# Pair attention on eight cores: four heads weighed in 32-column tiles, denominators from key sums, a projection behind the weighing, and orders written as tables

## The chip, the cores and the metric

The kernel runs on all 8 cores of one Trainium2 chip, each with 4 of the 32 sequences, with no traffic between cores. Time is device microseconds of the slowest core for the whole program. PE is TensorE (matrix products into 8 PSUM banks), DVE is VectorE, ACT is ScalarE, POOL is GpSimd (it can't read PSUM), SP issues the transfers.

## The reference

Each sequence is 256 tokens of 128 numbers. Six layers with residuals follow each other: a gated feed-forward layer, a one-head attention, the feed-forward layer again, a ternary linear layer, a 16-head attention with heads of 64, and the ternary layer again. Everything is float32.

```python
x = x + 0.5 * _L0_ffn_ref(_layernorm(x), ...)
x = x + _L0_attn_ref(_layernorm(x), ...)
x = x + 0.5 * _L0_ffn_ref(_layernorm(x), ...)
x = x + 0.5 * _L1_ffn_ref(_layernorm(x), ...)
x = x + _L1_attn_ref(_layernorm(x), ...)
x = x + 0.5 * _L1_ffn_ref(_layernorm(x), ...)
# inside _L1_attn_ref, H, D = 16, 64:
qkv = x @ W_qkv + b_qkv                      # 128 -> 3 * 1024
k = k + pos_enc[None, :, None, :]
scores = jnp.einsum('bqhd,bkhd->bhqk', q, k) / scale
attn = jax.nn.softmax(scores, axis=-1)
out = jnp.einsum('bhqk,bkhd->bqhd', attn, v)
return out.reshape(b, s, H * D) @ W_out + b_out
```

## The kernel before

**Stages.** The first five layers are called A to E here (feed-forward, small attention, feed-forward, ternary, and the layer norm that splits its result into a rounded part `x_hi` and a rest `x_lo`). They run for sequences 0 to 3 side by side and fill roughly the first quarter of the time; those of the later sequences lie between the first pairs of the big attention. Then comes the pair loop: 32 pairs of heads (8 a sequence, `Pair(n)`), and after each sequence its last ternary layer, with the store.

**Setup of the values.** W_v and W_out are multiplied head by head into one 128-column matrix (`vo_turn_pe`, `vo_pe`, L370 and L391, with ACT and DVE splitting the products into `wvo_hi` and `wvo_lo`). The values of a head are thus 128 columns wide and already projected. The first four pieces of W_qkv are split by ACT (L344) and by DVE or POOL (L351). W_qkv (1.5 MB) is the last transfer that `setup_sync` issues, behind W_out.

**A pair in the loop.** PE projects keys and queries (L1210 to L1212, three products of rounded parts). ACT, DVE and POOL split them into `halves_of`; SP sends them with four DMAs into the places `qk_parts` (the steps cross and place). PE makes row maxima of both heads, one after the other in bank 2 (L1228), DVE reduces them (L1429), PE turns the maxima (L1237), and ACT copies them into a row of the operand (L1376, two copies). Then the scores with their maxima taken off (L1252, L1253, banks 4 and 5), exponentials on ACT (L1348), and the weighing (L1274): for each head and each half of the queries two fp32 matmuls, the exponentials being the weights and 129 columns of values the moving side; column 129 holds ones and gives the denominators. DVE inverts them (L1410), and adds the divided even head to x (L1416). The odd head is divided by ACT (L1368) and collected by POOL in `odd_sum` (L1481); L1404 adds that once a sequence. The values come in 8 parts a sequence of three 512-column products (L1300 to L1302), copied by ACT (L1357).

**The order.** Each engine executes its own list in order and waits on semaphores. The lists come from a planner in the kernel: it simulates all chains with written durations, four times over, and takes the best plan. It places the splitting copies of W_qkv where it expects the load to have come (22.0 us in `LOADED`).

## Time and profile before

| | us |
|---|---|
| median of 3 runs | 242.32 (242.13 to 245.45) |
| the profiled execution, slowest core | 240.9 |
| all cores in it | 237.0 to 240.9 |
| PE busy | 220.4 (92%) |
| DVE, ACT, POOL busy | 155.5, 149.0, 81.0 |

The profiled execution's span is 1.4 us under the median. Busy counts a matmul from its start to its modelled end; matmuls that follow each other overlap, so a cost in a stream is read from start to start. The granted clock is a share of 2.4 GHz.

### The profile page before, as it was taken

The numbers are of one execution on the slowest core, as the hardware profiler recorded it, in microseconds if no ns is written. First come the engines' busy times: TensorE is split into PE (matmuls) and PEld (weight loads), VectorE is DVE, ScalarE is ACT, GpSimd is POOL, SyncE is SP. The second block draws the span as 40 slices with busy tenths as digits, with TensorE's granted clock in tenths as the row PEclk, the third lists the DMA queues.
The fourth block names the chain that finished last, engine by engine and source line by source line (L and its number), as shares of the span: only waits on it lengthen the run. The fifth ranks groups of instructions, "written<-read, shape, count | busy, mean of one in ns | idle before, by whom it ended". The sixth has DMA issues, their size and how long they took to land.

```text
span 240.9 us, 6690 instructions; the slowest of 8 cores (237.0 to 240.9 us)
## 1 busy us (share of the span) xinstructions
PE 220.4 (92%) x1636; PEld 203.2 (84%) x1636; DVE 155.5 (65%) x479; ACT 149.0 (62%) x376; POOL 81.0 (34%) x135
## 2 busy tenths in 40 slices
PE   6668698999989999999989999999999999999972
PEld 6557686978979989999979999999999999999871
DVE  4684576667876676667786565577755668655533
ACT  4434465555657777775845767767677676776530
POOL 4643244033634234253233212324223321432211
PEclk9999799999999999999999999999999999999999
DMA  5893000000499687555775473675777659665000
GB/s 132 76 236 137 3 1 0 4 0 0 88 230 217 143 192 177 142 133 131 173 171 132 128 172 103 156 192 121 176 175 168 164 136 211 166 165 134 5 0 23
DMA packets 18572, 29.60 MB, mean 123 GB/s; under 512 B 2510, under 2 KB 14312, under 8 KB 18408
## 3 DMA queue, kind: packets, MB, share of 16 engines
q1 hardware_dynamic: 18388, 29.12, 50.7%
q8 instruction: 15, 0.25, 0.4%
q14 instruction: 21, 0.17, 0.2%
q10 hardware_dynamic: 148, 0.07, 0.2%
HBM read 3.49 MB, written 0.52 MB: 17 GB/s over the span
## 4 chain that ended last, share of the span: by engine, by line
PE 74%; DMA 8%; issue 5%; SPq 4%; ACT 3%; DVE 3%; POOL 0%; DVEq 0%; ACTq 0%; POOLq 0%
PE bank L1274 23%; PE bank L1228 7%; DMA w_raw<-in_L_attn_W_qkv 7%; PE bank L1252 7%; PE bank L1253 6%; PE bank L1300 3%; PE bank L1301 3%; PE bank L1210 3%; PE bank L1302 3%; PE bank L1211 3%; PE bank L1212 3%; DMA qk_parts<-halves_of 2%; PE bank L1237 1%; PE bank L391 1%; PE bank L614 1%
## 5 line engine op out<-in xcount | busy, mean ns | idle before, releaser
L1274 PE MATMUL bank<-v,w_raw 128*128 128x129 f32 x512 | 68.5, 278 | 1.8 <-ACT w_raw L1348 0.6
L1429 DVE TENSOR_REDUCE nm<-bank 128x2 fp32r<-128x512 f32 x64 | 44.1, 689 | 33.6 <-PE bank L1228 33.0
L1274 PEld LDWEIGHTS bank<-v,w_raw 128*128 128x128 f32 x512 | 62.1, 191 | 3.8 <-issue 3.1
L1348 ACT ACTIVATE w_raw<-bank 128x512 f32<-128x512 f32 x64 | 37.7, 596 | 9.6 <-PE bank L1253 9.6
L1481 POOL TENSOR_TENSOR odd_sum<-o_odd,odd_sum 128x256 f32<-128x256 f32 x24 | 17.5, 728 | 55.7 <-ACT o_odd L1368 55.7
L1463 POOL TENSOR_TENSOR halves_of<-k_sum,halves_of 128x256 fp32r<-128x256 f32 x32 | 23.5, 736 | 36.8 <-ACT halves_of L1387 36.4
L1252 PE MATMUL bank<-qk_parts 128*128 128x256 f32 x128 | 34.5, 294 | 0.8 <-ACT qk_parts L1376 0.8
L1253 PE MATMUL bank<-qk_parts 128*128 128x256 f32 x128 | 32.9, 281 | 0.0
L1376 ACT CAST qk_parts<-bank 1x256 fp32r<-1x256 f32 x64 | 23.2, 363 | 13.2 <-PE bank L1237 12.2
L1228 PE MATMUL bank<-qk_parts 128*128 128x256 f32 x128 | 27.8, 299 | 1.4 <-ACT qk_parts L1376 1.0
L1416 DVE SCALAR_TENSOR_TENSOR x<-bank,rden,x 128x128 f32<-128x128 f32 x72 | 22.0, 347 | 6.2 <-DVE rden L1410 6.1
L1252 PEld LDWEIGHTS bank<-qk_parts 128*128 128x128 f32 x128 | 24.2, 189 | 1.2 <-issue 0.9
L1393 ACT ACTIVATE halves_of<-bank,bqkv 128x256 fp32r<-128x256 f32 x32 | 15.2, 475 | 15.7 <-PE bank L1212 15.6
L1228 PEld LDWEIGHTS bank<-qk_parts 128*128 128x128 f32 x128 | 19.6, 189 | 5.9 <-issue 5.1
L1253 PEld LDWEIGHTS bank<-qk_parts 128*128 128x128 f32 x128 | 24.3, 190 | 0.1
L1357 ACT COPY v<-bank 128x512 f32<-128x512 f32 x32 | 18.6, 582 | 6.0 <-PE bank L1302 5.7
L1210 PE MATMUL bank<-x_hi,wqk_hi 128*128 128x256 f32 x64 | 20.3, 317 | 0.4 <-DVE x_lo L782 0.4
L1368 ACT ACTIVATE o_odd<-bank,rden 128x128 f32<-128x128 f32 x56 | 17.1, 355 | 2.9 <-DVE rden L1410 2.9
L461 POOL TENSOR_TENSOR rstd<-var_eps,minus_half 128x2 f32<-128x2 f32 x24 | 17.4, 726 | 3.6
L1211 PE MATMUL bank<-x_lo,wqk_hi 128*128 128x256 f32 x64 | 18.0, 281 | 0.0
L1212 PE MATMUL bank<-x_hi,wqk_lo 128*128 128x256 f32 x64 | 17.9, 280 | 0.0
L1410 DVE RECIPROCAL rden<-bank 128x2 f32<-128x2 f32 x64 | 10.7, 167 | 10.4 <-PE bank L1274 8.2
(145 smaller groups left out, 417.0 us busy)
## 6 DMA issues: line engine op xcount, KB each, us to landing
qk_parts<-halves_of SPq DMA_DIRECT2D x64, 256.0 KB, 3.8
qk_parts<-halves_of SPq DMA_DIRECT2D x64, 128.0 KB, 2.5
w_raw<-in_L_attn_W_qkv SPq DMA_DIRECT2D x1, 1536.0 KB, 16.2
wout<-in_L_attn_W_out SPq DMA_DIRECT2D x1, 512.0 KB
out<-x SPq DMA_DIRECT2D x4, 128.0 KB, 3.2
x<-in_x SPq DMA_DIRECT2D x1, 384.0 KB, 5.1
w_raw<-in_L_attn_w_qkv SPq DMA_DIRECT2D x1, 192.0 KB, 4.2
x<-in_x SPq DMA_DIRECT2D x1, 128.0 KB, 2.0
```

Source lines behind the costliest of these rows:

```text
L1210: eng.matmul(out, wqk_hi[:, z, cols], x_hi[:, t.b, :], start=True, stop=False)
L1211: eng.matmul(out, wqk_hi[:, z, cols], x_lo[:, t.b, :], start=False, stop=False)
L1212: eng.matmul(out, wqk_lo[:, z, cols], x_hi[:, t.b, :], start=False, stop=True).then_inc(q["k_ready"] if z else q["q_ready"], 1)
L1228: mm = eng.matmul(halves(MAX_BANK, S)[:, j, :], q_twice[:, par, t.at, j * P:(j + 1) * P], k_parts[:, par, t.at, :], start=True, stop=True)
L1252: eng.matmul(out, k_parts[:, par, t.at, keys], q_twice[:, par, t.at, :], start=True, stop=False)
L1253: mm = eng.matmul(out, k_ones[:, par, t.at, keys], q_rest[:, par, t.at, :], start=False, stop=True)
L1274: mm = eng.matmul(o_head(t, par)[:, j, :], p1[:, t.slot, par, c, j * P:(j + 1) * P], v1[:, c, 2 * t.pr + par, :], start=(c == 0), stop=(c ...
L1348: eng.activation(p1[:, t.slot, par, :, :], halves(S_BANK[par], S), ACT.Exp, scale=ATTN1_SCALE).then_inc(q["exp_ready"], 1)
L1376: eng.copy(q_rest[row:row + 1, par, t.at, :], banks[MAX_BANK][row:row + 1, 0:S]).then_inc(q["mT_copied"], 1)
L1416: eng.scalar_tensor_tensor(out=x[:, t.b, j, :], in0=o_head(t, par)[:, j, 0:C], scalar=rden1[:, t.slot, par, j:j + 1], in1=x[:, t.b, j, :], ...
L1429: eng.tensor_reduce(nm1[:, t.slot, :, M_ROW[par]], halves(MAX_BANK, S), AX_X, ALU.max, negate=True).then_inc(q["max_ready"], 1)
L1463: eng.tensor_tensor(k_lo[:, t.at], k_sum[:, t.slot, :], k_hi[:, t.at].bitcast(F32), ALU.subtract).then_inc(q["k_lo_ready"], 1)
```

## The change

1. **Values not projected.** The product of W_v and W_out is gone with its steps. W_qkv is split whole (6 pieces), and values have 64 columns a head: G is 2 in place of 4, and a part of 512 columns holds 8 heads, so 4 parts a sequence.
2. **Weighing by quads.** `Quad(m)` is four heads, two pairs. In `weigh(t, f)` the weights are now 32 columns of the values, the moving side is 256 queries of exponentials, and each of the four heads writes 32 partitions of PSUM, which puts it in another 32-column tile of the array; f is which half of the 64 value columns. The result stands turned: value columns in partitions.
3. **Denominators.** POOL adds the two key halves of each head's exponentials (`key_sums`); PE multiplies them with ones, in the same four tiles (`denominators`; for the last quad the second pair is summed by PE itself). DVE turns the sums in 32x32 blocks, inverts 8 columns, turns them back spread over 32 rows (`share1`), and multiplies the weighed heads (`o_T`).
4. **A projection.** `project_out`: for each query half two fp32 matmuls of 128 columns with rows of W_out in the order of the tiles; DVE adds the result to x. ACT's divisions and POOL's collecting are gone. W_out's bias is added by POOL once a sequence. W_out is loaded last, in 8 DMAs, the biases' values in 2 of their own, W_qkv before them.
5. **Banks and slots.** The second head's maxima go to bank 4, that of the first scores; exponentials have 4 slots in place of 2.
6. **Orders as tables.** The planner is gone; `ORDER` names each engine's steps: A0 to E3 the layers, n0 to n31 the pairs, m0 to m15 the quads, b0 to b3 the sequences.

```diff
-PG = PAIRS // G
-VW = C + 1
+QUADS = H // 4
-G = 4
+G = 2
...
+    n13.max0 n17.queries n13.max1 n19.keys b1.values3 n13.turn m5.den n18.queries n13.scores0 n14.max0 m4.project
...
+            sp.dma_start(w1_raw[:, 0:3 * HD], W_qkv1[:, :]).then_inc(u["attn1_w_loaded"], 16)
...
+            for g, f in ((g, f) for g in range(4) for f in range(2)):
+                sp.dma_start(wout[g * Q4:(g + 1) * Q4, f * QUADS:(f + 1) * QUADS, :],
+                             head_rows[g, :, f]).then_inc(u["attn1_b_loaded"], 16)
...
                 else:
-                    eng.wait_ge(q["max_ready"], 2 * t.n + 1)
+                    eng.wait_ge(q["exp_ready"], 2 * t.n - 1)
...
-                for j in range(J):
-                    for c in range(J):
-                        mm = eng.matmul(o_head(t, par)[:, j, :], p1[:, t.slot, par, c, j * P:(j + 1) * P],
-                                        v1[:, c, 2 * t.pr + par, :], start=(c == 0), stop=(c == J - 1))
+                if f == 0:
+                    eng.wait_ge(q["exp_ready"], 4 * (t.m + 1))
+                    eng.wait_ge(q["v_copied"], t.b * VG + J * (t.i // (QUADS // G) + 1))
+                    wait(eng, q["o_ready"], 2 * t.m)
+                for c in range(J):
+                    for g in range(4):
+                        head = 4 * t.i + g
+                        mm = eng.matmul(o_bank(t, f)[tile_rows(g), :], v1[:, c, head, f * Q4:(f + 1) * Q4],
+                                        p1[:, t.pairs[g // 2].exp_at, g % 2, c, :], start=(c == 0), stop=(c == J - 1))
...
+                    for g in range(4):
+                        mm = eng.matmul(out[tile_rows(g), :], ones[:, 0:Q4], key_sums[:, t.slot, g, :], start=True, stop=True)
...
+                for j in range(J):
+                    for f in range(2):
+                        mm = eng.matmul(out_bank(t)[:, j, :], o_T[:, t.slot, f, j * P:(j + 1) * P],
+                                        wout[:, f * QUADS + t.i, :], start=(f == 0), stop=(f == 1))
...
+                if step == "turned":
+                    eng.wait_ge(q["den_ready"], t.m + 1)
+                    wait(eng, q["inverted"], t.m)
+                    eng.transpose(den_turned[:, :], den_bank(t)).then_inc(q["den_turned"], 1)
+                elif step == "inverse":
+                    eng.wait_ge(q["den_turned"], t.m + 1)
+                    wait(eng, q["share_ready"], t.m)
+                    eng.reciprocal(inverse[:, :], den_turned[:, 0:S:Q4]).then_inc(q["inverted"], 1)
+                elif step == "share":
+                    eng.wait_ge(q["inverted"], t.m + 1)
+                    wait(eng, q["o_ready"], 2 * (t.m - 1))
+                    eng.transpose(share1[:, t.slot, :], inverse[:, :].unsqueeze(2).to_broadcast([P, S // Q4, Q4])
+                                  ).then_inc(q["share_ready"], 1)
+                elif step in ("o0", "o1"):
+                    f = int(step[-1])
+                    eng.wait_ge(q["share_ready"], t.m + 1)
+                    eng.wait_ge(q["pv_ready"], 2 * t.m + (1 + f if t.last else 2))
+                    wait(eng, q["out_ready"], t.m - 1)
+                    eng.tensor_tensor(o_T[:, t.slot, f, :], o_bank(t, f), share1[:, t.slot, :],
+                                      ALU.mult).then_inc(q["o_ready"], 1)
+                elif step == "add":
+                    eng.wait_ge(q["out_ready"], t.m + 1)
+                    wait(eng, q["x_added"], t.m)
+                    eng.wait_ge(s_e["bias_added"], t.b + 1)
+                    eng.tensor_tensor(x[:, t.b], x[:, t.b], out_bank(t), ALU.add).then_inc(q["x_added"], 1)
...
+                elif step in ("sum0", "sum1"):
+                    par = int(step[-1])
+                    eng.wait_ge(q["exp_ready"], 2 * t.n + par + 1)
+                    wait(eng, q["den_ready"], t.n // 2 - 1)
+                    eng.tensor_tensor(key_sums[:, t.n // 2 % 2, 2 * (t.n % 2) + par, :], p1[:, t.exp_at, par, 0, :],
+                                      p1[:, t.exp_at, par, 1, :], ALU.add).then_inc(q["summed"], 1)
```

**PE in the middle of the loop.** Before, a stretch in which weighings (L1274) stand between maxima, scores and projections, with a values part (L1300 to L1302):

```order
L1300 MATMUL bank<-wvo_hi,x_hi 128x512
L1301 MATMUL bank<-wvo_lo,x_hi 128x512
L1302 MATMUL bank<-wvo_hi,x_lo 128x512
L1228 MATMUL bank<-qk_parts 128x256 x2
L1274 MATMUL bank<-v,w_raw 128x129 x4
L1210 MATMUL bank<-x_hi,wqk_hi 128x256
L1211 MATMUL bank<-x_lo,wqk_hi 128x256
L1212 MATMUL bank<-x_hi,wqk_lo 128x256
L1228 MATMUL bank<-qk_parts 128x256 x2
```

A head's weighing, four calls of 129 columns, stands between the maxima of the two heads. After, the end of a pair's two maxima (L933), the quad's denominators (L988) and weighings (L972), the turn of the maxima (L942) and the first scores:

```order
L933 MATMUL bank<-qk_parts 128x256 x4
L957 MATMUL bank<-qk_parts 128x256
L958 MATMUL bank<-qk_parts 128x256
L957 MATMUL bank<-qk_parts 128x256
L958 MATMUL bank<-qk_parts 128x256
L988 MATMUL bank<-key_sums,ones 32x256 x4
L972 MATMUL bank<-w_raw,v 32x256 x8
L942 MATMUL bank<-ident_r,nm 66x128 x2
L972 MATMUL bank<-w_raw,v 32x256 x8
```

The tiled work, rows with 32 output partitions, now lies behind the second maxima and before and after the turn, in every second pair; in all there are 35 such stretches in PE's list.

**ACT in the start.** Before, the first splitting copy of W_qkv (L344) stands behind the copies of the small attention's first queries and values (L645, L648), ahead of layer A of the last sequence (L541, L544) and of the small attention's first exponentials (L652):

```order
L549 ACTIVATE work<-bank 128x256
L648 COPY work<-bank 128x256
L344 CAST wqk_hi<-w_raw 128x512
L541 ACTIVATE work<-bank 128x256
L544 ACTIVATE work<-work 128x256
L423 COPY bqkv<-bank 128x24
L344 CAST wqk_hi<-w_raw 128x512
L652 ACTIVATE work,den<-bank,nmax 128x256 x2
```

After, the same copy (L476) stands behind the exponentials (L703) of the first two sequences:

```order
L699 COPY work<-bank 128x256
L703 ACTIVATE work,den<-bank,nmax 128x256 x2
L699 COPY work<-bank 128x256
L691 COPY xT<-bank 128x2x128
L703 ACTIVATE work,den<-bank,nmax 128x256 x2
L476 CAST w_hi<-w_raw 128x512
L707 COPY work<-bank 128x512
L476 CAST w_hi<-w_raw 128x512
```

The first piece has moved behind four exponentials and their copies, and the pieces are spread further apart.

## Rows read from the trace of the kernel before

**Rows 1.** Page, granted clock of TensorE in 40 slices of the span:

```profile
PEclk9999799999999999999999999999999999999999
```

**Rows 2.** Stretches: us, busy PE, PEld, DVE, ACT, POOL (instructions), clock, DMA, GB/s:

```profile
0.00:60.00 60.00, 49.08 (x300) 42.36 (x300) 37.67 (x136) 29.37 (x78) 22.68 (x47) 0.97 0.27 59
60.00:232.00 172.00, 167.23 (x1307) 157.38 (x1306) 114.16 (x330) 118.98 (x297) 57.13 (x86) 1.00 0.63 151
```

**Rows 3.** Groups: line, engine, shapes, count | busy us, mean ns | idle before:

```profile
L1274 PE MATMUL bank<-v,w_raw 128*128 128x129 f32 x512 | 68.5, 278 | 1.8 <-ACT w_raw L1348 0.6 <-DVE x L1416 0.5 <-ACT o_odd L1368 0.4
...
L1429 DVE TENSOR_REDUCE nm<-bank 128x2 fp32r<-128x512 f32 x64 | 44.1, 689 | 33.6 <-PE bank L1228 33.0
...
L1416 DVE SCALAR_TENSOR_TENSOR x<-bank,rden,x 128x128 f32<-128x128 f32 x72 | 22.0, 347 | 6.2 <-DVE rden L1410 6.1
...
L1481 POOL TENSOR_TENSOR odd_sum<-o_odd,odd_sum 128x256 f32<-128x256 f32 x24 | 17.5, 728 | 55.7 <-ACT o_odd L1368 55.7
...
L680 DVE TENSOR_TENSOR x<-x,bank 128x256 f32<-128x256 f32 x4 | 1.6, 411 | 0.9 <-PE bank L632 0.9
```

**Rows 4.** Timeline of PE in the loop: start us, length us, instructions:

```profile
129.36 2.00 PE L1274 MATMUL bank<-v,w_raw 128*128 128x129 f32 x16
131.11 0.48 PE L1228 MATMUL bank<-qk_parts 128*128 128x256 f32 x2
131.43 0.39 PE L1300 MATMUL bank<-wvo_hi,x_hi 128*128 128x512 f32 x1
...
132.12 1.05 PE L1274 MATMUL bank<-v,w_raw 128*128 128x129 f32 x8
```

**Rows 5.** Timeline of PE about the 64-row products of L391:

```profile
45.90 0.64 PE L532 MATMUL bank<-wT,work 128*128 128x128 f32 x4
46.37 1.06 PE L625 MATMUL bank<-work 128*128 128x128 f32 x8
47.36 1.16 PE L391 MATMUL bank<-wout,v 64*128 64x128 f32 x8
48.45 0.44 PE L698 MATMUL bank<-ident,x 128*128 128x128 f32 x2
48.72 1.03 PE L632 MATMUL bank<-work 128*128 128x256 f32 x4
49.59 0.61 PE L606 MATMUL bank<-wT,xT 128*128 128x128 f32 x4
```

**Rows 6.** Stretches about W_qkv's arrival, and the ACT instruction that waited for it:

```profile
22.00:25.00 3.00, 1.15 (x6) 0.66 (x4) 0.41 (x1) 0.00 (x0) 0.00 (x0) 1.00 0.11 45
25.00:28.00 3.00, 1.89 (x9) 1.92 (x10) 2.22 (x7) 2.73 (x9) 0.27 (x1) 0.62 0.01 3
...
25.06 0.62 ACT L344 CAST wqk_hi<-w_raw 128x512 fp32r<-128x512 f32 x1 [3.35 <-DMA w_raw<-in_L_attn_W_qkv]
```

**Rows 7.** Chain that ended last, in the start: start us, share us, work:

```profile
35.19 0.60 PE bank L370 x4
...
37.09 1.08 PE bank L391 x8
...
57.27 1.08 PE bank L391 x8
```

**Rows 8.** Chain that ended last, in the end:

```profile
229.46 0.13 PE bank L1237 x2
...
230.09 0.24 issue
...
231.20 0.61 ACT w_raw L1348
231.81 0.28 issue
...
233.32 0.18 DVE rden L1410
...
235.52 0.14 DVE stats L1423
```

More of the change, by code:

```diff
@@ L79, in __init__ @@
         self.at = n % SLOTS
+        self.exp_at = n % EXP_SLOTS
     def back(self, lag):
@@ L846, in misc_before @@
-        def misc_before(t, place):
-            at = [use[:2] for use in MISC_USES].index((t.pr, place)) + len(MISC_USES) * t.b
-            for before in range(at - 1, -1, -1):
-                b, k = divmod(before, len(MISC_USES))
-                _, _, what, part, back = MISC_USES[k]
-                if in_misc(what, b - back):
-                    return what, part, b - back
-            return None
-        STAGE = dict(zip(("keys", "queries", "sums", "split keys", "split queries", "rest of keys",
-                          "rest of queries", "cross", "place", "maxima 0", "maxima 1", "turn maxima", "turned maxima",
-                          "scores 0", "scores 1", "exp 0", "exp 1", "weigh even",
-                          "weigh odd", "even", "odd", "divide odd", "add odd"), STAGES))
@@ L1154, in macaron_kernel @@
-        best, first = None, order
-        for _ in range(PLANS):
-            end, starts = latest(plan(first))
-            if best is None or end < best[0]:
-                best = end, {name: list(steps) for name, steps in chain_steps.items()}
-            first = lambda s, starts=starts: starts[s, place[s]]
-        chain_steps.update(best[1])
-        warm = {}
-        at, seen = 0.0, False
-        for k, (begin, s, layer, step, us) in enumerate(chain_steps["pe"]):
-            seen = seen or (s >= LOOP and step == "maxima 0")
-            if k and not seen and begin - at > WARM_GAP:
-                warm[k] = int((begin - at - WARM_GAP) * WARM_SHARE / 0.11)
-            at = begin + us
@@ L1199, in attn1_pe, with values_heads @@
+        def values_heads(part):
+            g, j = divmod(part, J)
+            return j, slice(g * HG, (g + 1) * HG)
         def attn1_pe(eng):
@@ L1336, in attn1_pe, with quad, batch @@
-            return part
+                elif step in ("scores0", "scores1"):
+                    scores(t, int(step[-1]))
+            def quad(step, t):
+                if step in ("weigh0", "weigh1"):
+                    weigh(t, int(step[-1]))
+                elif step == "den":
+                    denominators(t)
+                elif step == "project":
+                    project_out(t)
+            def batch(step, b):
+                if step[:6] == "values":
+                    values(b, int(step[-1]))
+                elif step == "turn":
+                    tern_turn(b)
+                elif step == "project":
+                    tern_project(b)
@@ L1338, in wait_halves_placed @@
+            return dict(n=pair, m=quad, b=batch)
         def wait_halves_placed(eng, t):
@@ L1466, in attn1_pool, with pair @@
+            return dict(n=pair, m=quad, b=batch)
         def attn1_pool(eng):
-            def part(name, t):
-                if name == "rest of keys":
+            def pair(step, t):
+                if step == "rest":
                     if t.n == 0:
```

999 lines of the change are left out of this document (378 added, 621 removed).

## Prediction

> **What bounds the kernel now.** I began with the page's slices, PE's granted clock is 9 tenths or more everywhere but in one slice, about 27 us in [rows 1]. Next the table of stretches: from 60 to 232 us PE is busy 167.2 of 172 us, ACT 119.0, DVE 114.2 and POOL 57.1 [rows 2]. So the pair loop is bound by TensorE, and a change there is worth what it takes off the sum of PE's starts, not what it takes off another engine. The first 60 us are different: PE has 49.1 us busy, and waits decide.
>
> Then the groups by line. The dearest is the weighing, L1274: 64 heads x 4 calls are 256 matmuls, yet 512 records stand there, so an fp32 matmul is two records of one matmul, one behind the other [rows 3]. "Busy" counts overlapping latencies, so I read costs from start to start: 16 records of the weighing go from 129.36 to 131.11 us, 109 ns each; one values part (three records of 512 columns) goes from 131.43 to 132.12 us, 0.69 us [rows 4].
>
> **PE work in the loop that goes.** All 512 weighing records: 512 x 0.109 = 55.8 us. Values have 64 columns a head in place of 128, so 4 parts a sequence in place of 8: 16 x 0.69 = 11.0 us. Together 66.8 us.
>
> **PE work that comes.** Three things:
> 1. The projection: 16 quads x 4 fp32 matmuls of 128 columns, 128 records. The like of it is L532, 4 records from 45.90 to 46.37 us, 0.117 each; in a stream 0.112 [rows 5]. 14.4 us.
> 2. Weighing and denominators in 32-column tiles: 16 calls for weighing and 4 for the denominators in each quad, two records each, and 4 more in the last: 644 records of 256 columns. What one costs alone is seen at L632: 4 records of 256 columns from 48.72 to 49.59 us, 0.217 each, say 0.215 [rows 5]. What four in different column tiles cost, no row shows. Bounds: nothing overlaps, 0.215 a record, 138.5 us; all four overlap, 0.054, 34.8 us. The diff writes them tile 0, 1, 2, 3, then the next keys, so each neighbouring call is in another tile. I take 0.060, four together with a tenth for the start of each bundle: 38.6 us.
> 3. Going in and out of the tiles. PE's order has 35 stretches of weighing or denominators between full-width work. The nearest row is L391, whose matmuls take 64 rows of the array: L625's 8 records before it take 0.99 us where 8 x 0.112 is 0.90, L391's 8 take 1.09, and the two records of L698 after it take 0.27 where 0.22 is usual; 0.33 us too much in all [rows 5]. Its weights are 128 columns wide, here 32, so I take 0.30: 10.5 us. Below, 4 us if most fall where PE waits anyway; above, 12 us.
>
> The Trainium skill ("TensorEngine Tiling (Array Packing)", Key Properties) says that changing the tiling mode drains the engine; the gaps about L391 agree.
>
> Loop: -66.8 + 14.4 + 38.6 + 10.5 = -3.3 us.
>
> **The other engines in the loop.** None becomes the bound by its sum. DVE: 4.5 updates of 347 ns and 4 reciprocals of 0.17 us a quad go, 2.2 us [rows 3, 8]. Two multiplications and one addition of 128x256 out of PSUM come, 411 ns each by L680; one small reciprocal; and two transposes that no row shows, which I put between 0.3 and 0.69 us (the 128x512 reduce), 0.42 taken: again 2.2 us [rows 3]. ACT only loses work, the divisions of odd heads and 16 copies. POOL loses 28 additions and gains 64 key sums, by the same 728 ns: +26 us, to some 83 of 170 [rows 2, 3]. Its key sums are late work; behind them stand the key rests, which the placing DMA needs, four pairs ahead. DVE waits in order for the denominators and for both weighings; behind them stand the reductions, for which PE waits. That cover is the stretch between a pair's second maxima and its turn.
>
> **The start.** Two gains. First, ACT stands before its first splitting copy of W_qkv for 3.35 us, until 25.06 us, with the first layers' work queued behind it; in 22 to 25 us PE is busy 1.15 us of 3, and in the next 3 its clock is 0.62 [rows 6]. In the new ACT order that copy comes behind the exponentials of B0 and B1, and the load is issued four DMAs earlier, with 0.64 MB less ahead of it. Worth 3.3 us, and some 1 us of clock. Second, the product of W_v and W_out falls away: three of its four groups stand on the chain with 1.08 us, and one turn with 0.60 [rows 7]: 3.8 us. That is 8.1; the new loads (8 for wout, all needed before the biases) and two more pieces to split may return some. I take -7, with 3 and 9.5 as bounds.
>
> **The end.** Now from the end of the last pair's first exponential (231.81 us) the path goes by weighing, reciprocal and two updates to the statistics at 235.52 us [rows 8]. Counted from the second exponential's end, 232.3, that is 3.2 us. New: hop 0.28, denominators 0.65, both weighings 1.7, hop 0.25, second multiplication 0.42, hop 0.25, projection 0.9, hop 0.25, addition 0.42: 5.2 us. +2, bounds +1 and +4.
>
> **Sum.** -3.3 - 7 + 2 = -8.3 on 240.9 us of the profiled execution, 232.6. The median of the runs shown is 1.4 above it, so **234.0 us**.
>
> **Rivals.**
> A, half overlap, and slower. If matmuls start strictly in their order, the second record of a call waits for the first (same tile, 0.215), and the next tile's first record waits behind it. Then two run at a time, 0.1075 a record: 69.2 us in place of 38.6. That is +22.3 in all, 264.6 us. For it speaks the count of two records a call, one behind the other [rows 3, 4]; against it, that full-width records follow each other without a gap, so one can stand ready behind a running one. The point that decides: the change breaks even at 0.073 us a record (2.9 side by side), and is 2% slower from 0.080. The Trainium skill ("TensorE: Matmul & The Clock Gate", Part 3, The mechanism) states that matmuls are monotone in start and end, strictly in order; that is this rival's rule, and no run here shows it yet. The same part gives 3.07 times for four row tiles; as an estimate by that page, 0.070 a record, the sum would be 240.5.
> B, the change doesn't do what it says: no overlap, 0.215 a record, +92, about 334 us. For it, only that no row shows tiles side by side.
> C, a new wait. Second maxima now go to bank 4, which the first exponential must leave, and the first scores need that bank's reduction. Round that bank: scores 0.5, hop 0.28, exponential 0.60, maxima 0.24, hop 0.24, reduction 0.69, turn 0.13, hop 0.24, first copy 0.4: 3.3 us [rows 3, 8], against a pair's 5.1 (167.2 / 32 less 0.1): it fits, with 1.8 to spare. DVE in order behind the denominators' steps could eat that. At 0.3 us a pair it costs 9.6: 243.6 us.
>
> **How the numbers follow.** Four side by side, without a wait of that size, 0.68: 223 to 243 us, nine parts in ten under 237.5. C, 0.13: 238 to 252. A, 0.14: 258 to 272. B, 0.02. Faster than 223, 0.03 (a drained switch that hides behind waits, a better start). The range 223 to 252 leaves out A, B and the last. A measurement of this kernel can tell about 2%, 4.8 us, from no change. Faster: 0.60 + 0.03 = 0.63; within: 0.08 + 0.10 = 0.18; slower: 0.03 + 0.14 + 0.02 = 0.19.
>
> **What would show it.** Starts of the tiled records: 32 of a quad's weighing in 1.9 us (right), 3.4 (A), 6.9 (B). The gap before and after each tiled stretch, 0.1 each side. The loop's first maxima 6 to 7 us earlier than before, ACT without a stand of 3 us near 22, PE's clock at 1.00 from 25 to 28. PE's idle in the loop still under 6 us; if it is 15, C. From the last exponential to the last statistics 5.2 us. I am wrong above all if a record of the tiles takes more than 0.065.

## The result, and the profile after

| | before | after |
|---|---|---|
| median, us | 242.22 (242.06 to 245.45, 4 runs) | 225.4 (225.03 to 226.02, 4 runs) |
| profiled execution, slowest core | 240.9 | 222.5 |
| first maxima of the pair loop start | 68.5 | 59.9 |
| first maxima to last scores | 162.6 | 149.0 |
| last scores to the end | 9.8 | 13.5 |

The ratio is 0.9316, with an interval of 0.9292 to 0.934: 16.8 us less, twice the 8.3 forecast. In some executions of these kernels the cores of one die ran at a lower granted clock (0.80 to 0.92) and took longer; the times and ratios here leave them out. The three stretches of the table make up the difference of the two spans: 8.6 us at the start, 13.6 in the loop, and 3.7 given back at the end. The profiled execution of after lies 2.9 us under its median, that of before 1.3, so the spans differ by 18.4 us where the medians differ by 16.8.

The table is of the slowest core of each kernel. In these two executions the loop takes the same on all eight cores (162.6 to 162.8 us before, 149.0 to 149.1 after), while the start differs from core to core: the first maxima lie between 64.6 and 68.5 us before and between 57.0 and 59.9 after. By the median of the eight cores the start gained 7.5 us (66.3 to 58.8) in place of 8.6. A difference of 1 us at the start is thus not clear of noise.

The page of the profile after, its busy times and the granted clock:

```profile
PE 208.6 (94%) x1808; PEld 168.4 (76%) x1808; DVE 157.6 (71%) x432; ACT 123.5 (56%) x300; POOL 108.3 (49%) x173
...
PEclk9999999999999999999999999999999999999999
```

The dip of [rows 1] is gone. TensorE is still the bound. ACT is busy 25 us less and POOL 27 more; whether ACT's relief has a part in PE's shorter waits, no run separates. The costliest groups (line, engine, operation, shapes, count, busy us and mean ns, idle before):

```profile
L1204 POOL TENSOR_TENSOR key_sums<-w_raw 128x256 f32<-128x256 f32 x62 | 44.8, 732 | 43.5 <-ACT w_raw L1090 42.5
...
L972 PE MATMUL bank<-w_raw,v 128*32 128x256 f32 x512 | 33.7, 383 | 0.0
```

The weighing has again 512 records, now of 256 columns in place of 129, and half the busy time of [rows 3]. PE waited for nobody ahead of one. The same stretch of the loop as in the order shown above, on PE's timeline (start us, length us, instructions):

```profile
149.75 0.47 PE L933 MATMUL bank<-qk_parts 128*128 128x256 f32 x2
150.15 0.64 PE L988 MATMUL bank<-key_sums,ones 128*32 128x256 f32 x8
150.61 1.05 PE L972 MATMUL bank<-w_raw,v 128*32 128x256 f32 x16
151.59 0.33 PE L942 MATMUL bank<-ident_r,nm 128*66 128x128 f32 x2
151.85 1.07 PE L972 MATMUL bank<-w_raw,v 128*32 128x256 f32 x16
152.85 0.38 PE L957 MATMUL bank<-qk_parts 128*128 128x256 f32 x1
```

The 8 denominators take 0.46 us from start to start, 0.057 each. The 16 weighings behind them take 0.98 us with the way out, 0.055 to 0.061 each. The single records show it finer: they start in bundles of four within 20 ns (150.153, 150.159, 150.166, 150.173), and the next bundle comes 216 ns later. So a record costs 0.054 us, and the last bundle of a stretch holds PE for about 0.33 us in place of 0.216, which is the way out.

The stretches that answer to [rows 6], where ACT stood for W_qkv:

```profile
22.00:25.00 3.00, 2.82 (x20) 2.46 (x20) 2.43 (x9) 1.22 (x4) 0.79 (x2) 1.00 0.01 3
25.00:28.00 3.00, 2.95 (x17) 2.34 (x16) 2.83 (x13) 2.00 (x8) 0.97 (x2) 1.00 0.03 5
```

PE is busy 2.82 of 3 us, where it had 1.15, at full clock. ACT's first splitting copy starts at 29.9 us without a wait, and the first keys at 51.7 us where they stood at 60.4.

[Rows 6] were read on core 7, the slowest. In the same execution of the kernel before, five of the eight cores came to the copy when W_qkv was there already; the stand of ACT was 3.35 us on core 7, 1.98 and 1.38 on two others. On core 4 (ACT's timeline, then the stretch):

```profile
22.23 0.62 ACT L344 CAST wqk_hi<-w_raw 128x512 fp32r<-128x512 f32 x1
```

```profile
22.00:25.00 3.00, 3.00 (x20) 2.50 (x19) 2.89 (x8) 2.77 (x9) 0.02 (x2) 1.00 0.04 8
```

No wait stands behind the copy's row, and PE is busy all 3 us. Core 4's first keys stood at 56.6 us, and on core 4 of the changed kernel at 49.1: 7.5 us earlier, with no stand on either side.

The end, which answers to [rows 8] (timeline of all engines, some lines left out):

```profile
209.35 1.08 ACT L1090 ACTIVATE w_raw<-bank 128x512 f32<-128x512 f32 x2 [1.06 <-PE bank L958]
...
211.33 0.41 PE L997 MATMUL bank<-key_sums,ones 128*32 128x256 f32 x2 [0.81 <-DVE x L1177]
...
212.59 0.45 DVE L1156 STREAM_TRANSPOSE den_turned<-bank 128x256 f32<-128x256 f32 x1 [1.62 <-PE bank L994]
...
213.59 0.45 DVE L1164 STREAM_TRANSPOSE share<-inverse 128x256 f32<-128x256 f32 x1 [0.17 <-DVE inverse L1160]
...
214.28 0.42 DVE L1171 TENSOR_TENSOR o_T<-bank,share 128x256 f32<-128x256 f32 x1 [0.24 <-PE bank L972]
214.89 0.42 DVE L1171 TENSOR_TENSOR o_T<-bank,share 128x256 f32<-128x256 f32 x1 [0.19 <-issue]
...
215.46 1.13 PE L1010 MATMUL bank<-wout,o_T 128*128 128x128 f32 x8 [0.69 <-DVE o_T L1171]
...
216.84 0.42 DVE L1177 TENSOR_TENSOR x<-x,bank 128x256 f32<-128x256 f32 x1 [1.00 <-PE bank L1010]
217.36 0.49 DVE L1183 BATCH_NORM_STATS2 stats<-x 128x6 f32<-128x128 f32 x2
```

From the end of the last exponential (210.43) to the first of the last statistics (217.36) it is 6.9 us. The forecast had 5.2, and the kernel before 3.2.

### The profile page after: what moved, and what is told of

It is laid out like the page before. It is cut to its first block, busy times and chain, and to the rows that moved or that the text cites. A ratio compares the mean times of both kernels' runs of the same rounds, so it can differ in the third digit from the quotient of the medians.

```text
span 222.4 us, 7019 instructions; the slowest of 8 cores (219.6 to 222.5 us)
## 1 busy us (share of the span) xinstructions
PE 208.6 (94%) x1808; PEld 168.4 (76%) x1808; DVE 157.6 (71%) x432; ACT 123.5 (56%) x300; POOL 108.3 (49%) x173
## 4 chain that ended last, share of the span: by engine, by line
PE 73%; DVE 12%; issue 8%; DMA 2%; POOL 1%; ACT 1%; DVEq 1%; SPq 0%; ACTq 0%; POOLq 0%
PE bank L972 12%; PE bank L957 8%; PE bank L933 7%; PE bank L1010 7%; PE bank L958 6%; PE bank L913 4%; PE bank L988 3%; PE bank L914 3%; PE bank L915 3%; PE bank L942 3%; PE bank L1027 2%; DMA w_raw<-in_L_ffn_W_v 2%; PE bank L546 2%; PE bank L581 2%; PE bank L1028 2%
## 5 line engine op out<-in xcount | busy, mean ns | idle before, releaser
L1204 POOL TENSOR_TENSOR key_sums<-w_raw 128x256 f32<-128x256 f32 x62 | 44.8, 732 | 43.5 <-ACT w_raw L1090 42.5
L972 PE MATMUL bank<-w_raw,v 128*32 128x256 f32 x512 | 33.7, 383 | 0.0
L933 PE MATMUL bank<-qk_parts 128*128 128x256 f32 x128 | 27.3, 298 | 0.2 <-ACT w_raw L1090 0.2
L972 PEld LDWEIGHTS bank<-w_raw,v 128*32 128x32 f32 x512 | 15.2, 109 | 9.3 <-issue 0.2
L527 POOL TENSOR_SCALAR var_eps<-moments 128x2 f32<-128x2 f32 x24 | 5.6, 232 | 32.8 <-DVE moments L522 32.6
L933 PEld LDWEIGHTS bank<-qk_parts 128*128 128x128 f32 x128 | 19.4, 189 | 2.6 <-issue 1.4
L913 PE MATMUL bank<-x_hi,w_hi 128*128 128x256 f32 x64 | 19.4, 303 | 1.1 <-DVE x_lo L825 1.1
L1148 DVE SCALAR_TENSOR_TENSOR k_sum<-bank,bqkv,pos 128x256 f32<-128x256 f32 x32 | 15.2, 474 | 5.0 <-PE bank L915 3.7
L1010 PE MATMUL bank<-wout,o_T 128*128 128x128 f32 x128 | 17.6, 280 | 0.8 <-DVE o_T L1171 0.7
L1138 DVE SCALAR_TENSOR_TENSOR halves_of<-bank,bqkv,halves_of 128x256 fp32r<-128x256 f32 x32 | 15.1, 473 | 4.4 <-ACT halves_of L1111 4.2
L914 PE MATMUL bank<-x_lo,w_hi 128*128 128x256 f32 x64 | 18.0, 280 | 0.0
L915 PE MATMUL bank<-x_hi,w_lo 128*128 128x256 f32 x64 | 17.9, 280 | 0.0
```

The costliest lines, as they stand in the source:

```text
L913: eng.matmul(out, w1_hi[:, z, cols], x_hi[:, t.b, :], start=True, stop=False)
L914: eng.matmul(out, w1_hi[:, z, cols], x_lo[:, t.b, :], start=False, stop=False)
L915: eng.matmul(out, w1_lo[:, z, cols], x_hi[:, t.b, :], start=False, stop=True).then_inc(q["k_ready"] if z else q["q_ready"], 1)
L933: mm = eng.matmul(halves(MAX_BANK[par], S)[:, j, :], q_twice[:, par, t.at, j * P:(j + 1) * P], k_parts[:, par, t.at, :], start=True, stop= ...
L972: mm = eng.matmul(o_bank(t, f)[tile_rows(g), :], v1[:, c, head, f * Q4:(f + 1) * Q4], p1[:, t.pairs[g // 2].exp_at, g % 2, c, :], start=(c ...
L1010: mm = eng.matmul(out_bank(t)[:, j, :], o_T[:, t.slot, f, j * P:(j + 1) * P], wout[:, f * QUADS + t.i, :], start=(f == 0), stop=(f == 1))
```

## The experiments

Line numbers in their rows are those of the kernel run and differ by a few from after's. Ratios are against the kernel before on the same chip; the changed kernel has 0.9316. A `...` in a diff marks lines left out.

### Are the tiles really side by side, and what sets their rate?

**tile_series.** The four matmuls of a bundle go to one tile, one behind the other, instead of to four:

```diff
-                for c in range(J):
-                    for g in range(4):
+                for g in range(4):
+                    for c in range(J):
```

> The changed kernel with one loop nest turned: the two key halves of a head are weighed one behind the other, so that four records in a row go to the same 32-column tile before the next tile's come. Theory 1 (each tile has its own short line, in which one record can stand ready behind a running one, and only the third blocks what comes behind it): a tile's third record stops the row until its second starts, so the tiles overlap only in part; 32 records of a quad take about 2 x (3 x 0.43 + 0.86) = 4.3 us in place of 1.73, and the kernel is 35 to 41 us slower, 260 to 267. Theory 2 (any number of records can pass each other, tiles are wholly independent): no change, 225. Theory 3 (strict order of starts) would have given pairs at a time already in the changed kernel, which its trace excludes.

Measured: 225.9 us, ratio 0.9364 (0.9315 to 0.9414), which overlaps the changed kernel's interval. The same stretch of the loop:

```profile
150.62 1.08 PE L972 MATMUL bank<-w_raw,v 128*32 128x256 f32 x16
151.63 0.34 PE L942 MATMUL bank<-ident_r,nm 128*66 128x128 f32 x2
```

16 records take 1.01 us where they took 0.98, and the loop 149.9 us in place of 149.0, on every core: theory 2, but for 0.9 us. The first four records still start within 33 ns (150.616 to 150.649), though one tile takes only one at a time (the next run) and the fourth tile's first record is now the thirteenth in order. So records of another tile pass those that wait for their own. What the Trainium skill states ("TensorE: Matmul & The Clock Gate", Part 3, The mechanism), that matmuls are monotone in start and end, would have made two at a time of the calls of the changed kernel and little more than one of these; the traces don't agree with it for matmuls in different column tiles.

**two_tiles.** The same number of matmuls, aimed at two tiles (heads 2 and 3 overwrite heads 0 and 1):

```diff
-                        mm = eng.matmul(o_bank(t, f)[tile_rows(g), :], ..., start=(c == 0), stop=(c == J - 1))
+                        mm = eng.matmul(o_bank(t, f)[tile_rows(g % 2), :], ..., start=True, stop=True)
```

> The changed kernel with its weighings (L972) aimed at two of the four column tiles: heads 2 and 3 of a quad write the partitions of heads 0 and 1 (their results are lost), and no accumulation over the key halves. As many matmuls of the same shape in the same order. Theory 1 (each tile takes 0.216 us for one of its records of 256 columns, and only tiles beside each other overlap): the 496 weighing records of the loop cost 0.108 us apiece in place of 0.054, 32 records of a quad last 3.5 us in place of 1.7, and the kernel comes to 225.4 + 26.8 = 252, some us less where the longer stretches cover waits (247 to 253). Theory 2 (the rate of 0.054 is that of starting small matmuls, whatever the tile): no change, 225 to 226.

Measured: 250.43 us, ratio 1.0365 (1.0327 to 1.0403), 25 us above the changed kernel. A quad whose two halves stand together:

```profile
151.91 3.62 PE L972 MATMUL bank<-w_raw,v 128*32 128x256 f32 x32
155.47 0.33 PE L942 MATMUL bank<-ident_r,nm 128*66 128x128 f32 x2
```

32 records from 151.91 to 155.47, less the way out, are 0.108 us each. In the loop all weighing records cost 54.5 us where they cost 29.3: twice the rate with twice the tiles. Theory 1 holds, and this is also the price of the forecast's rival A, for the weighings alone.

### What does it cost to go into the tiles and out?

**more_stretches.** A matmul of 32 output columns and 8 moving columns ahead of each projection from pair 12 on, 40 in all, 37 stretches more:

```diff
+                if t.n >= 12:
+                    eng.matmul(banks[K_BANK if z else Q_BANK][0:Q4, S:S + 8], ones[:, 0:Q4], ident[:, 0:8],
+                               start=True, stop=True)
```

> The changed kernel with one more matmul (32 columns wide, 8 queries of the identity, its result read by nobody) ahead of each projection of keys and of queries from pair 12 on: 40 more calls, and 72 tiled stretches in place of 35. Theory 1 (a stretch costs 0.3 us net, its own two records 0.1): 37 x 0.3 + 40 x 0.1 = 15 us slower, about 240. Theory 2 (hidden in waits): under 5 us slower, 226 to 230.

Measured: 232.8 us, ratio 0.964 (0.9594 to 0.9686), between the two theories. The loop takes 158.0 us in place of 149.0 on every core, so 0.24 us a stretch, the two small records with it (the median rose by 7.4 us, which gives 0.20). The forecast's 0.30 was taken from a way into and out of 64 rows [rows 5]; it is near this from above.

**merged.** The opposite: the second half of the weighing right behind the first, 23 stretches in place of 35 (one place of PE's table shown):

```diff
-    n4.max1 n8.queries m1.weigh0 n4.turn m1.den n9.queries n4.scores0 n5.max0 n4.scores1 n10.keys n5.max1
-    n10.queries m1.weigh1 n5.turn
+    n4.max1 n8.queries m1.weigh0 m1.weigh1 n4.turn m1.den n9.queries n4.scores0 n5.max0 n4.scores1 n10.keys n5.max1
+    n10.queries n5.turn
```

> The changed kernel with the second weighing of each quad moved in PE's table to stand right behind the first: 23 tiled stretches in place of 35, the work is the same. Theory 1 (a stretch costs about 0.3 us of PE's stream, net): 12 x 0.3 = 3.6 us faster, 221 to 222, less what the turn of the maxima loses by standing 0.9 us later behind both weighings in most quads. Theory 2 (the switches hide in waits that PE has there anyway, and the second weighing covers the copies of the turned maxima): no gain, and up to 0.4 us a quad lost where the first scores now wait for those copies: 226 to 232.

Measured: 233.1 us, ratio 0.9664 (0.9617 to 0.971), 8 us slower: theory 2 in its direction, and 1 us beyond its range. The weighing itself became cheaper, 27.7 us for the loop's records in place of 29.3. But PE now waits (line, waited for: us in total, times, longest):

```profile
PE bank L958 <- ACT qk_parts L1099: 7.1, 9, 1.0
PE bank L943 <- DVE nm L1135: 2.6, 4, 0.7
```

In the changed kernel from 60 us on these two kinds are 0.9 us together:

```profile
PE bank L942 <- DVE nm L1134: 0.6, 2, 0.4
PE bank L957 <- ACT qk_parts L1098: 0.3, 1, 0.3
```

The half weighing between the maxima and their turn, or between the turn and the scores, is the cover of DVE's reduction and ACT's copy. A stretch is dear at 0.24 us and here worth more as a cover.

**fewer_end.** The denominators of quads 0, 5, 11 and 14 were moved to the second half of the weighing (31 stretches), and the last denominators to bank 1:

```diff
-    n13.turn m5.den n18.queries n13.scores0 n14.max0 m4.project n14.max1 m5.weigh1
+    n13.turn n18.queries n13.scores0 n14.max0 m4.project n14.max1 m5.den m5.weigh1
...
-            return banks[MISC if t.m < EARLY_QUADS else LATE_BANK][:, 0:S]
+            return banks[K_BANK if t.last else MISC if t.m < EARLY_QUADS else LATE_BANK][:, 0:S]
```

> The changed kernel with two edits meant to gain: the denominators of quads 0, 5, 11 and 14 stand right ahead of the second half of the weighing (31 tiled stretches in place of 35), and the last quad's denominators go to the free bank 1, so that they needn't wait for the quad before to be added (PE stood 0.8 us there). Theory 1 (a stretch costs about 0.25 us net, and the last wait lies on the path of the end): 225.4 - 1.0 - 0.8 = 223.6. Theory 2 (denominators between other work cover a wait, as the weighings do): gain of the end alone or nothing, 224.6 to 225.5.

Measured: 227.87 us, ratio 0.9426 (0.9374 to 0.9479): slower, a miss of both theories. The loop grew from 149.0 to 152.7 us, while the stretch behind it shrank from 13.5 to 12.75. Even 0.45 us of denominators covered waits, and more is lost than their stretch cost:

```profile
PE bank L943 <- DVE nm L1139: 2.6, 5, 1.4
...
PE bank L934 <- ACT w_raw L1095: 1.1, 3, 0.7
```

**end_bank.** The second edit of fewer_end alone, the last denominators in bank 1 (with a wait for the last key sums of that bank, and the projection waiting for the addition before it):

```diff
+                elif t.last:
+                    eng.wait_ge(q["k_sum_ready"], 32)
```

> The changed kernel with the last quad's denominators in bank 1, which the keys no longer need, in place of bank 7, so that they don't wait for the addition of the quad before (PE stood 0.8 us there); no other order changes. In the kernel before this one, which had this edit too, the stretch from the last scores to the end had shrunk from 13.5 to 12.75 us, while four moved denominators cost more than that elsewhere. Theory 1 (the wait was on the path of the end): 225.4 - 0.7 = 224.7. Theory 2 (what follows is bound by the sum of PE and the share, whatever the start): within 0.2 us of 225.4.

Measured: 224.13 us, ratio 0.9264 (0.923 to 0.9298). The profiled span is 221.4 us in place of 222.5, and the stretch from the last scores to the end 12.75 in place of 13.5, as expected; on the eight cores it is 12.75 to 12.94 where it was 13.50 to 13.54. The intervals of the two ratios overlap a little (0.9292 and 0.9298), so the 0.8 us is shown by the traces and not by the ratios. It is the best version found.

### Bank 4 for the second maxima

**one_bank.** Both heads' maxima in bank 2, as before, with the waits of before:

```diff
-        MAX_BANK = (TURN_BANK, S_BANK[0])
+        MAX_BANK = (TURN_BANK, TURN_BANK)
...
-                elif t.n == 0:
-                    eng.wait_ge(s_e["x_lo_ready"], 2)
                 else:
-                    eng.wait_ge(q["exp_ready"], 2 * t.n - 1)
+                    eng.wait_ge(q["max_ready"], 2 * t.n + 1)
...
```

> The changed kernel with part 5 of the change undone in the banks: both heads' maxima in bank 2, the second behind the first's reduction, and the scores' banks free of maxima; the tables stay. Theory 1 (the loop's waits fell by 5 us because the second maxima need not wait for the first reduction): where the table puts the second maxima right behind the first, or 0.36 us behind, PE now stands for 0.4 to 0.7 us in each pair: 10 to 20 us slower, 235 to 245. Theory 2 (the fall of the waits comes from elsewhere, the reduction of the first has time enough behind other steps): under 3 us, 225 to 228.

Measured: 247.2 us, ratio 1.0238 (1.0198 to 1.0278), 2 us above theory 1's range. PE's wait:

```profile
PE bank L931 <- DVE nm L1132: 19.5, 28, 1.2
```

With this order of steps the second bank is worth 22 us, more than the whole change gained: the tables put the two maxima side by side, which one bank doesn't allow.

**before_two_banks.** The other way: the kernel before with the second maxima in bank 4. Its planner, told of the new waits, lays its plan anew.

```diff
-        Q_BANK, K_BANK, MAX_BANK, MISC, S_BANK = 0, 1, 2, 3, (4, 5)
+        Q_BANK, K_BANK, TURN_BANK, MISC, S_BANK = 0, 1, 2, 3, (4, 5)
+        MAX_BANK = (TURN_BANK, S_BANK[0])
...
-                    eng.wait_ge(q["max_ready"], 2 * t.n + 1)
+                elif t.n == 0:
+                    eng.wait_ge(s_e["x_lo_ready"], 2)
+                else:
+                    eng.wait_ge(q["exp_ready"], 2 * t.n - 1)
...
```

> The kernel before with one part of the change: the second head's maxima go to bank 4, with the changed kernel's waits; the planner lays its plan anew around it. Theory 1 (the 5 us by which PE's waits in the loop fell came from the bank): 236 to 239, waits in the loop under 10 us. Theory 2 (the old plan kept enough work between the two maxima; the waits fell because the new order has shorter pieces to lay in them): within 1 us of 242.

Measured: 268.21 us, ratio 1.1125 (1.1049 to 1.1201), 26 us slower, which neither theory had. Its first maxima come earlier (65.6 us), its loop takes 190.2 us in place of 162.6. Among PE's waits stands the one for bank 4, which the forecast's rival C spoke of, and a longer one for the copies of the maxima:

```profile
PE bank L1231 <- ACT qk_parts L1379: 5.5, 10, 1.0
...
PE bank L1231 <- ACT w_raw L1351: 2.2, 6, 0.4
```

All waits of the view in the loop come to 9 of the 28 us, and the granted clock fell too, where the kernel before had 1.00 (stretches):

```profile
60.00:100.00 40.00, 36.86 (x225) 32.88 (x226) 24.96 (x80) 21.92 (x53) 14.81 (x27) 0.87 0.52 126
```

So the run tells of a bad plan and not of the bank. What it does show: the old planner, told of the second bank, made no gain of it.

### Denominators by PE

**pe_sums.** POOL's key sums left out; PE multiplies ones with both key halves of the exponentials of all quads:

```diff
-                    for g in range(4):
-                        mm = eng.matmul(out[tile_rows(g), :], ones[:, 0:Q4], key_sums[:, t.slot, g, :], start=True, stop=True)
+                for c in range(J):
+                    for g in range(4):
+                        mm = eng.matmul(out[tile_rows(g), :], ones[:, 0:Q4], p1[:, t.pairs[g // 2].exp_at, g % 2, c, :],
+                                        start=(c == 0), stop=(c == J - 1))
```

> The changed kernel without POOL's key sums: PE multiplies ones with both key halves of every head's exponentials, as the changed kernel does for half of the last quad. POOL loses 64 additions of 0.73 us; PE gets 4 calls more a quad (124 records in all). Theory 1 (PE's sum sets the loop, and a tiled record costs 0.054 us whatever it multiplies): 225.4 + 6.7 = 232. Theory 2 (POOL's lateness is part of PE's remaining waits): 226 to 229, as waits fall with it.

Measured: 230.23 us, ratio 0.9507 (0.9465 to 0.9548), 4.8 us slower. In the loop the denominators cost 14.2 us in place of 7.7 (120 records more, 0.054 each), and the loop took 154.7 in place of 149.0: 5.7 of the 6.5 arrive. Theory 1, with 0.8 us less waiting. POOL is down from 108.3 to 64.6 us busy, and that bought nothing else.

### The start

**before_late_split.** In the kernel before, one number of the planner: W_qkv is taken to be there at 25.5 us.

```diff
-LOADED = 7.4, (8.0, 9.0, 22.0, ...
+LOADED = 7.4, (8.0, 9.0, 25.5, ...
```

> The kernel before with one number changed: the planner takes W_qkv to be loaded at 25.5 us in place of 22.0, which puts ACT's splitting of it behind work of layer B, so that ACT doesn't stand for the load. Theory 1 (the stall was worth its 3.4 us and more on the path to the first pairs): 238 to 239.5, first maxima 3 to 4 us earlier than 68.5. Theory 2 (the chain that the change removed, product of W_v and W_out with its splits, was what held the start, the stall lay beside it): within 1 us of 242, and the start's 8.6 us came from the removed chain.

Measured: 244.37 us, ratio 1.0116 (1.0045 to 1.0188), which neither theory had. ACT no longer stands, but the clock fell at another place (page, granted clock):

```profile
PEclk9958999999799999999999999999999999999997
```

First keys come at 61.4 us, first maxima at 70.7, later than before. A plan is a whole: one stall out, another dip in. The run says nothing of the stall's worth.

**old_loads.** In the changed kernel the load of W_qkv is issued last again (13.5 us in place of 6.4):

```diff
-            sp.dma_start(w1_raw[:, 0:3 * HD], W_qkv1[:, :]).then_inc(u["attn1_w_loaded"], 16)
             sp.dma_start(bqkv_rows[0:2 * PAIRS, :], ...
...
                              head_rows[g, :, f]).then_inc(u["attn1_b_loaded"], 16)
+            sp.dma_start(w1_raw[:, 0:3 * HD], W_qkv1[:, :]).then_inc(u["attn1_w_loaded"], 16)
```

> The changed kernel with W_qkv issued last again, behind the biases, positions and the eight parts of W_out. It is then issued at about 15.3 us in place of 6.4 and lands at about 27 in place of 18.6; ACT reaches its first splitting copy at 29.9 us. Theory 1 (the stall went because the copy stands later in ACT's order; the order of the loads is not needed for it): within 1 us of 225.4, no wait of ACT on W_qkv. Theory 2 (the earlier issue is what the start lives on): 228 to 230, with a stand of ACT or PE before the first split.

Measured: 225.15 us, ratio 0.9308 (0.9263 to 0.9353). No change, as theory 1 had it. The load landed sooner than I had put it, 8.7 us after its issue, at about 22 us; ACT comes by at 29.4. The new order of the loads is worth nothing here.

**stall_back and stall_full.** On top of that, ACT's first splitting copy of W_qkv is moved ahead in its order, first to the place that the kernel before had, then further:

```diff
 stall_back
-    B0.exp0 B0.exp1 B1.values B2.turned B1.exp0 B1.exp1 setup.w1_hi0 B0.mixed
+    setup.w1_hi0 B0.exp0 B0.exp1 B1.values B2.turned B1.exp0 B1.exp1 B0.mixed
 stall_full
-    A2.relu A2.square A3.relu B0.turned
+    A2.relu A2.square setup.w1_hi0 A3.relu B0.turned
```

> The kernel of the run with the old order of the loads (W_qkv issued last, landing at about 27 us; it took 225.2, like the changed kernel), and in ACT's order the first splitting copy of W_qkv stands again where the kernel before had it, behind the first values of layer B and ahead of its exponentials. ACT will stand there from about 22 until 27 us. Theory 1 (the forecast's step: the stall was worth its length, 3.3 us and 1 of clock): first keys and first maxima 4 to 5 us later, 229 to 230.5. Theory 2 (the stall lay beside the slack of the start; what held the first pairs was the product of W_v and W_out): under 227, first keys within 1.5 us of 51.7.

> As the run before it with the stall, whose ACT came to the copy only at 26.8 us, when W_qkv was there: W_qkv is issued last (in that run at 13.6 us, 10.0 to landing), and the first splitting copy stands still earlier in ACT's order, behind the square of sequence 2 in layer A, where ACT comes by at about 20.3 us. It will stand there until 22.5 to 24, with the gates of layer A and all of layer B queued behind. Theory 1 (the stall of ACT is worth its length): first keys 2.3 to 4 us later, 227.7 to 230. Theory 2 (the start has slack there): first keys within 1 us, under 226.5.

Measured for stall_back: 226.25 us, ratio 0.9337 (0.9312 to 0.9362). ACT reached the copy at 26.8 us and didn't wait, so no stall was put back and neither theory was tested; first keys come 0.4 us later. The changed kernel runs layer B's steps later than the old one did, so the old place is no longer ahead of the load. Measured for stall_full: 229.6 us, ratio 0.9496 (0.9444 to 0.9548). ACT stands, longer than I had written, and PE behind it (ACT's timeline; then the stretches):

```profile
23.02 0.62 ACT L476 CAST w_hi<-w_raw 128x512 fp32r<-128x512 f32 x1 [5.63 <-DMA w_raw<-in_L_attn_W_qkv]
```

```profile
22.00:25.00 3.00, 0.93 (x4) 0.96 (x5) 0.05 (x1) 1.75 (x5) 0.00 (x0) 0.73 0.04 16
25.00:28.00 3.00, 3.00 (x14) 2.82 (x13) 1.29 (x5) 0.47 (x2) 0.00 (x0) 0.50 0.02 5
28.00:32.00 4.00, 3.95 (x19) 3.36 (x18) 2.67 (x11) 1.57 (x5) 0.97 (x2) 0.72 0.00 2
```

These are [rows 6] over again: PE nearly idle from 20 us on, then at 1.2 GHz when work comes back. First keys are 4.7 us late and stay so to the end (+4.2 on the median). All eight cores stand here, for 2.5 to 5.6 us, 3.5 at the median core, and the median core's first keys are 4.2 us late. So where ACT stands, it costs about its length and some 0.7 us more, the clock's share in it: theory 1.

**product_kept and product_pe.** The removed product of W_v and W_out put back beside everything else (turns, products in four groups, splits, in bank 2; results unused), and then only PE's part of it, with no copies, splits or waits on them:

```diff
 product_kept
+    PE: B1.weigh setup.vo_t0 ... B3.values setup.vo_t1 ... B3.scores setup.vo0 ... B3.weigh setup.vo1 ... E0.turn setup.vo2 ... C2.turn setup.vo3
+                for k in range(4):
+                    mm = pe.matmul(banks[2][:, k * P:(k + 1) * P], wvT[r, half * 4 + k, :], wout[r, half * 4 + k, :],
+                                   start=True, stop=True)
```

> The changed kernel with the removed preparation of the values put back beside everything else: W_v turned (8 matmuls of 128 columns), multiplied with W_out in four groups (32 records), and split by ACT and DVE in four rounds, through bank 2; the first values wait for it, its results are not used. Theory 1 (this chain was worth the 3.8 us of the forecast at the start): 229 to 230, first maxima near 63.5 in place of 59.9. Theory 2 (the start gained by the stall and the new order, the chain lay in gaps): under 227.

> The changed kernel with only PE's part of the removed preparation, at the places of the run that kept it whole: 8 turns and 32 matmuls of 64 rows, with no copies, no splits and no waits of others on them; results unused. Together they take about 5.5 us of PE's starts. Theory 1 (the start is bound by PE's sum, the chain cost its matmuls): first keys 4 to 5 us later, 229.5 to 231. Theory 2 (the chain cost what ACT and DVE did in it and what they waited for): under 228, first keys under 2.5 us later than 51.7.

Measured for product_kept: ratio 0.9779 (0.9712 to 0.9847), which is 236.6 us on the before of its chip; first keys at 59.0 us (+7.3), first maxima at 73.5, with a wait for layer norms and the clock at 0.52 from 60 to 70 us:

```profile
53.27 2.05 PE L506 MATMUL bank<-wout,bqkv 128*128 128x128 f32 x16
57.16 0.56 PE L550 MATMUL bank<-ident,xn 128*128 128x128 f32 x2 [1.84 <-DVE xn L538]
```

Measured for product_pe: 227.49 us, ratio 0.9379 (0.9354 to 0.9404). The 40 records take 5.2 us of PE's starts, yet first keys come only 1.2 us late (the last 8 records lie behind them), first maxima 2.5, and the end 2.1; the median core's span is 3.1 longer. So the matmuls alone cost 2 to 3 us, and the rest of the price that product_kept shows is in what ACT, DVE, the waits and the clock add. My places for these steps are not the planner's, so neither 11 us nor 2 is the product's own price; they say only that it can lie anywhere between, as the forecast's 3.8 does.

## Why the prediction was right and wrong

**Right: the bound and the mechanism.** PE's sum sets the loop, four tiles run side by side, no rival came. Rival A (two at a time) is out by the bundles of four and by tile_series; its price, forecast as +30.6 us over the whole kernel for 0.1075 a record, is measured by two_tiles as +25 for the weighings alone. Rival B is out by the same rows. Rival C, a wait at bank 4, shows 0.2 us in the changed kernel; the same bank in the old kernel's new plan brought 2.2.

**The step that failed: the loop's sum, "-3.3".** For the window of the table, first maxima to last scores, the forecast's own prices give -54.1 (496 weighing records) -10.4 (15 values parts) +12.6 (112 projection records) +36.0 (600 tiled records) +10.2 (34 stretches) = -5.7 us. Measured -13.6. By PE's starts:

| | forecast | measured |
|---|---|---|
| weighing that went | -54.1 | -52.2 |
| values | -10.4 | -9.9 |
| projection | +12.6 | +12.8 |
| tiled records | +36.0 | +32.4 |
| in and out of the tiles | +10.2 | +10.5 |
| waits of PE in the loop | 0 | -4.9 |
| work of the early layers in the window | 0 | -2.3 |

Two terms were mis-sized. "I take 0.060, four together with a tenth for the start of each bundle": it is 0.054, there is no such tenth; 3.6 us. And the sum had no term for PE's waits, though the text itself spoke of the cover that a pair needs. They fell from 13.5 to 8.6 us (gaps over each record's usual distance, most of them too short for the view of waits). What is called usual is a choice, and it moves a microsecond or two between the last two rows of the table; their sum, -7.2, is firm. That a wait is covered by a tiled piece is shown by merged (+8 us) and fewer_end; that the old kernel's longer pieces were what made it wait more is an inference. The second bank for the maxima and the 25 us less of ACT changed with them and may have a part in it; one_bank shows that the new order can't do without the bank, and the attempt to try the bank in the old kernel, before_two_banks, couldn't tell. Why the waits fell stays open. Apart from that, "-3.3" counted the last quad's records in the loop and once more in the end, about 2.4 us.

**The start, "I take -7".** Measured -8.6 on the slowest cores and -7.5 by the median of the eight, inside the bounds of 3 to 9.5. The size came out and its division didn't, which is luck. The forecast gave 3.3 us and some 1 us of clock to the stand of ACT. Where ACT stands, that is about the price (stall_full), but the rows were those of core 7; five of the eight cores had no stand, and core 4, one of them, still gained 7.5 us at its first keys. On such cores the gain comes from the rest of the change, the product and the new order, for which the forecast had 3.8. The load order, which the forecast named as a part of the cure, was no part of it (old_loads). How the 7.5 divides between the product and the order stays open, since the product was put back alone into an order not made for it.

**The end, "+2".** Measured +3.7, inside +1 to +4. From the last exponential to the statistics it took 6.9 us where the forecast had 5.2 (its terms add up to 5.1). The denominators waited for the addition of the quad before in the same bank (+0.6, and end_bank takes it back). They and the weighings took 2.8 us from the first start to the last end in place of 2.35 (+0.45). The shares were ready only at 214.04 us, 1.6 behind the denominators, so that both multiplications lay on the path and not only the second (+0.5). The projection took 1.4 us from its start to the addition where 1.15 stood in the sum (+0.25, the hop with it).

**DVE and POOL.** The two transposes took 443 and 439 ns (0.42 taken), the multiplications 418 (411), the key sums 732 (728). DVE's busy time went from 155.5 to 157.6 us.

## What to carry to other kernels

When work is cut from a kernel bound by one engine's sum, also ask what the new pieces do to that engine's waits: small pieces that can be laid between a step and its successor may be worth as much as the cut itself, and joining them to save a switch can lose it (0.24 us saved a stretch, 8 us lost by 12 stretches). Put an order and its buffers down as one decision: the second bank for the maxima was worth 22 us with the new order, and the old planner, told of it, laid a plan that was 26 us slower. A stand of an in-order engine early in the program costs about its length on the core that has it, even when that engine is half idle overall. But look at all cores before pricing it: here five of eight had none, and the start gained as much on them.

## What the runs showed of the hardware

- fp32 matmuls of 32 output columns in four column tiles: 0.054 us a record of 256 moving columns against 0.217 alone [rows 5], exactly a fourth, in two tiles 0.108. They pass each other: four in a row to one tile cost 0.03 us more in 16 records (tile_series, 1.01 us in place of 0.98).
- A way into the tiles and out again: 0.24 us with two tiny records, measured over 37 of them (more_stretches, the loop 9.0 us longer).
- DVE's 32x32 block transposes of 128x256 out of PSUM take 443 ns, little more than an addition of that size (416).
- After a stretch in which PE was busy 0.93 of 5 us (20 to 25), the granted clock was 0.50 for the next 3 us of work (stall_full), the same fall as in [rows 1] and [rows 6].
